# Cross-attention: the transposes, shifts and output projection of a chunk behind both blocks of scores, not between them

### What is the reference?

```python
q = x @ Wq.T + bq;  k = context @ Wk.T + bk;  v = context @ Wv.T + bv
q, k, v = (u.reshape(B, -1, 16, 16).transpose(0, 2, 1, 3) for u in (q, k, v))
attn = softmax(einsum('bhtd,bhcd->bhtc', q, k) / sqrt(16), axis=-1)
out = einsum('bhtc,bhcd->bhtd', attn, v)
return out.transpose(0, 2, 1, 3).reshape(B, T, D) @ Wo.T + bo
```

### What was edited?

In chunks that aren't mixed, the pieces come behind the second list on TensorE, in the order of the banks and of the drains. ScalarE drains a chunk's pieces behind all four of its exponentials; before, it drained them between the second and the third. Mixed chunks keep their order.

```diff
@@ drain_order
     if is_mixed(chunk):
         return [first[1], second[1], first[0], second[0], pieces[0]]
-    return first + pieces + second
+    return first + second + pieces
@@ TensorE, loop over the chunks
                             n = woven(b, g, c, 0, n, first)
+                            n = woven(b, g, c, 1, n, second)
                             for i in range(len(pieces)):
                                 fill(b, n + i, g)
-                            n = woven(b, g, c, 1, n + len(pieces), second)
+                            n += len(pieces)
@@ ScalarE, loop over the chunks (now behind the loop over the pairs)
-                            if is_mixed(PLANS[b][g][c]):
-                                if pair == 1:
-                                    n += len(drain_order(PLANS[b][g][c]))
-                                    drain(b, n - 1, g)
-                                continue
-                            for item in [item for part in PLANS[b][g][c][2 * pair:2 * pair + 2] for item in part]:
-                                if item[0] in BY_ACT:
-                                    drain(b, n, g)
-                                n += 1
+                        for item in drain_order(PLANS[b][g][c]):
+                            if item[0] in BY_ACT:
+                                drain(b, n, g)
+                            n += 1
```

### What does the profiler show before the change?

How to read it: one execution, slowest core, us unless ns; L and a number is a source line. 1 busy time by engine, 2 the same in 40 slices (tenths; PEclk the granted TensorE clock), 3 DMA queues, 4 the chain that set the end, 5 groups by cost and what they waited for, 6 DMA issues and landing times. The chain is left out here.

```text
span 1900.5 us, 38671 instructions
## 1 busy us (share of the span) xinstructions
PE 1760.5 (93%) x13810; PEld 1054.4 (55%) x13810; DVE 1436.6 (76%) x2973; ACT 1193.5 (63%) x2503; POOL 545.2 (29%) x654
## 2 busy tenths in 40 slices
PE   6898865899999999999999999999999999789999
PEld 5777754446545645654654664564565332457875
DVE  5888772788888888888888889888888892384355
ACT  4333321278877877877887787887788776525541
POOL 2101101423133143224413314223331000046675
PEclk9999977599999999999999999999999996699999
DMA  6000007505431730731533263073063100245564
GB/s 201 2 2 1 2 6 176 88 2 112 85 70 63 134 70 2 164 80 24 121 77 70 78 119 70 24 160 79 8 127 85 21 1 1 92 135 155 177 191 129
DMA packets 67436, 152.29 MB, mean 80 GB/s; under 512 B 12384, under 2 KB 39008, under 8 KB 67104
## 3 DMA queue, kind: packets, MB, share of 16 engines
q1 hardware_dynamic: 60432, 131.20, 29.8%
q0 software_dynamic: 6816, 18.62, 3.7%
HBM read 95.82 MB, written 53.23 MB: 78 GB/s over the span
## 5 line engine op out<-in xcount | busy, mean ns | idle before, releaser
L1488 DVE TENSOR_REDUCE x_mx<-x_ps 128x1 f32<-128x512 f32 x1536 | 958.3, 683 | 177.4 <-PE x_ps L1096 112.2
L1380 ACT ACTIVATE x_probs<-x_ps 128x512 f32<-128x512 f32 (+1 forms) x1664 | 873.6, 600 | 292.7 <-PE x_ps L1240 292.5
L1240 PE MATMUL x_ps<-x_qst,x_kst 50*128 50x512 f32 (+1 forms) x1664 | 625.3, 449 | 22.1 <-ACT x_probs L1380 21.7
L1222 PE MATMUL x_ps<-x_probs,x_vst 128*17 128x512 f32 (+1 forms) x3328 | 452.0, 616 | 6.4 <-ACT x_ou L1357 4.5
L1240 PEld LDWEIGHTS x_ps<-x_qst,x_kst 50*128 50x128 f32 (+1 forms) x1664 | 277.9, 185 | 118.3 <-ACT x_probs L1380 98.2
L1096 PE MATMUL x_ps<-x_kst,x_qst 48*128 48x512 f32 x826 | 316.7, 416 | 1.6
L1174 PE MATMUL x_ps<-x_kst,x_qst 48*128 48x512 f32 x710 | 271.2, 476 | 17.9 <-ACT x_kp L1331 11.1
L1174 PEld LDWEIGHTS x_ps<-x_kst,x_qst 48*128 48x128 f32 x710 | 118.6, 195 | 183.8 <-DVE x_mx L1488 136.1
L1096 PEld LDWEIGHTS x_ps<-x_kst,x_qst 48*128 48x128 f32 x826 | 153.8, 186 | 11.4 <-DVE x_mx L1488 10.4
L2026 POOL DMA_INDIRECT f_xt<-rows_x,f_ids x78 | 78.1, 1001 | 250.0 <-DVE f_ids L2203 212.0
L1414 POOL TENSOR_TENSOR x_vst<-x_kp,x_bv 128x320 f32<-128x320 f32 x32 | 27.9, 870 | 359.0 <-ACT x_kp L1331 330.6
(11 more groups left out here) (254 smaller groups left out, 2849.4 us busy)
## 6 DMA issues: line engine op xcount, KB each, us to landing
x_kst<-k_parts SPq DMA_DIRECT2D x192, 200.1 KB, 8.6
k_parts<-x_kp SPq DMA_DIRECT2D x16, 1601.0 KB, 5.6
x_kp<-in_ctxT SPq DMA_DIRECT2D x8, 1601.0 KB, 7.7
x_qst<-q_parts SPq DMA_DIRECT2D x192, 64.0 KB, 2.4
sorted_y<-f_yt SPq DMA_DIRECT2D x26, 384.0 KB
q_parts<-x_qp SPq DMA_DIRECT2D x8, 1024.0 KB, 4.3
x_all<-in_x SPq DMA_DIRECT2D x8, 512.0 KB, 3.9
rows_x<-f_xn SPq DMA_DIRECT2D x8, 512.0 KB, 8.1
```

The source lines that it names most:

```text
L1222: m = pe.matmul(ps[32 * j:32 * j + HD + 1, PV, :], vst[g][0:w, q, j, :], probs[0:w, slot, :], start=q == 0, stop=q == SC - 1)
L1240: pe.matmul(ps[0:w, n % S_BANKS, :], kst[g][rows, pair, c * P:c * P + w], qst[g][rows, pair, :], start=True, stop=True).then_inc(s_filled, 1)
L1380: nc.scalar.activation(probs[0:w, s % (2 * GH), :], ps[0:w, s % S_BANKS, :], ACT.Exp, scale=HD ** -0.5).then_inc(exp_done, 1)
L1488: nc.vector.tensor_reduce(out=mx[:, 2 * pair + half, t, i:i + 1], in_=o, axis=AX.X, op=ALU.max).then_inc(drained_v, 1)
```

### How fast was the old version?

| | us |
|---|---|
| median of 3 runs | 1888.65 (1883.42 to 1906.93) |
| the profiled execution | 1902.39 |
| its span | 1900.5 |
| TensorE (PE) busy | 1760.5, 93% of the span |
| VectorE (DVE) busy | 1436.6, 76% |
| ScalarE (ACT) busy | 1193.5, 63% |
| GpSimd (POOL) busy | 545.2, 29% |

### Faster or slower?

Run time went up by 1.9%.

The changed kernel took 1930.38 us in the median (1918.70 to 1933.35, four runs), beside 1887.23 us for the kernel before; the ratio is 1.0193, with a 95% interval of 1.0143 to 1.0243. It is slower, by about twice the 1.0% that was forecast, and the time lies above the range of 1892 to 1920 us. With the 25 runs of the kernel before that accompanied the experiments, its median is 1894 us and the gap 36 us. The ratios leave out slow runs, those more than 1.5% above the fastest of their kernel, and the medians don't, so a ratio can differ from the quotient of its medians.

The account below looks back on a forecast made before the run. TensorE was taken to set the time, so only its idle time counts. 65 x 0.3 + 7 x 0.5 = 23 us, less some 4 us, gave 1908 us, 1.0% slower, between 1892 and 1920 us.

Parts of the forecast that it names:

- no work moved, TensorE's idle time decides: Cross-attention, eight batches: TensorE is busy 93% of the span, no work is added, so only its idle time counts.
- about 0.3 us for a chunk with shift, oT or xnT: Unmixed chunks: a piece behind both blocks no longer fills the fourth score's wait; 0.3 us more, about 65 chunks with first wo.
- the first wo chunk was priced like those: First output-projection chunk of a batch: counted among the about 65 chunks that lose 0.3 us each.
- 0.5 us for the second wo chunk: Second output-projection chunk: tails stand last, so its fourth score comes one product sooner; about 0.5 us for each of 7.
- the norm chunk was put at nothing: 31 norm chunks: the tails' eight matmuls in the first block keep the fourth score late enough; about nothing.
- the 4 us taken off: TensorE: one change between half-array and full-array work goes, and transposes run straight into the product with the values; some 4 us less.
- the sum of 19 us: Whole kernel: 65 x 0.3 + 7 x 0.5 = 23 us more, with some 4 us taken off.

### Why was the prediction right in its direction and wrong in its size?

**The main cause.** In 104 chunks the change moved transposes and projections from between the two blocks of scores to behind them. (oT, xnT and norm are transposes, shift turns the negated maxima into rows, and wo is the output projection, in two pieces a batch. Tails are the short last products of the maxima.) The scores use three PSUM banks in turn, so a chunk's fourth score needs the first exponential to be done; it starts 0.65 us behind the start of that exponential. Before the change the moved piece gave TensorE work in that time. Now TensorE waits for 0.24 us and does the piece later. A kernel with the whole change, but with the piece directly ahead of the fourth score, brought shift chunks from 2.96 back to 2.69 us and oT chunks from 3.21 back to 2.90 us, and took away 23.7 of the change's 33.0 us. Both are read at equal clock: from a fit of time against TensorE's mean granted clock over all runs, at a clock of 0.957 for every kernel. Its median of 1918 us, against 1894 before and 1930 for the change, understates that, as those runs had a clock of 0.949 and not 0.957.

**Right: no work moved, TensorE's idle time decides.** TensorE is busy for 1760.5 us before and after. Scores waited 87 times before and 158 times after.

**Right: about 0.3 us for a chunk with shift, oT or xnT.** The forecast took the 2.63 us of a chunk without a piece and added the piece, 3.22 us for oT. Measured were 3.21 us for oT and 3.22 for xnT. The growth was 0.27 us for a shift, and 0.30 and 0.32 for oT and xnT. These 59 chunks make 17 us.

**Wrong: the first wo chunk was priced like those.** The forecast put it among the chunks at 0.3 us. It grew from 4.24 to 5.17 us in the median. The timeline of the kernel after says what was missed:

```profile
875.85 0.50 PE L1240 MATMUL x_ps<-x_qst,x_kst 50*128 50x512 f32 x1 [0.24 <-ACT x_probs L1381]
...
876.95 1.99 PE L1205 MATMUL x_ps<-x_wo,x_oT 128*128 128x256 f32 x8 [0.60 <-DVE x_mx L1484]
```

Behind both blocks the piece is fifth in a rotation of four banks and needs the bank of the chunk's first maximum, and VectorE hasn't reduced that yet: it was busy for 1.08 us with a layer normalisation (L1473, from 875.22) and started this chunk's maxima only at 876.22. So wo waits 0.60 us for a bank, on top of the 0.24 us. Between the blocks it took a bank that had been filled in the chunk before. In six of the seven batches wo waits for this bank, for 3.8 us in total; in the seventh it doesn't wait, and there the chunk takes 4.56 us, 0.32 more than before, as forecast. With both wo pieces between the blocks again, the rest of the change kept, the kernel was 10.4 us faster at equal clock, and the forecast had 5.6 us for the same 14 chunks (7 x 0.3 + 7 x 0.5).

**Right: 0.5 us for the second wo chunk.** Its tails stand last, so the forecast had its fourth score wait with one product less ahead of it. It grew by 0.54 us, to 4.92. The traces bear the reason out: a chunk with its tails last and no piece takes 2.99 us and not 2.63, and with the 1.93 us of wo added that is 4.92.

**Wrong: the norm chunk was put at nothing.** The tails' eight matmuls were to keep its fourth score late enough. In the kernel after, the chunk reads:

```profile
904.47 2.06 ACT L1381 ACTIVATE x_probs<-x_ps 128x512 f32<-128x512 f32 x4 [0.44 <-PE x_ps L1240]
904.64 0.47 PE L1240 MATMUL x_ps<-x_qst,x_kst 50*128 50x512 f32 x1
...
905.12 0.18 PEld L1240 LDWEIGHTS x_ps<-x_qst,x_kst 50*128 50x128 f32 x1 [0.32 <-ACT x_probs L1381]
```

The fourth score starts 0.65 us behind the first exponential here too, and its weight load sat idle for 0.32 us until then. The tails hide part of that, not all: 0.14 us more for each of 31 chunks, 4.3 us.

**Wrong: the 4 us taken off.** The forecast expected a gain from one change less between half-array and full-array products and from the piece running straight into the product with the values. No run shows it: 2.63 us and the piece's 0.59 us make 3.22, and chunks with oT and xnT took 3.21 and 3.22.

So the sum of 19 us should have been 32: some 4 us more for the first wo, 4 for norm, and nothing taken off. That isn't the whole distance from 1908 to 1930 us. The forecast was laid on 1888.65 us, the median of three runs; the median of 26 runs of the same kernel is 1894 us, and its times go from 1874 to 1911 us with the clock. Of the 42 us between 1888.65 and 1930.38, the change makes 33, the low base some 6, and the clock and scatter of four runs the rest.

**A cause I had in view, and that fell.** In the trace of the changed kernel TensorE's clock was granted at half, 1.2 GHz, for 6.8 us at the start of each of batches 1 to 7, which made a norm chunk there take 5.3 us and not 3.2. The kernel before had such a stretch at only one batch start, but a stretch of 61 us in its last batch. With both wo pieces back between the blocks, and all else of the change kept, the trace had two such stretches, and with norm and shift alone moved four. Over all runs the change had a mean clock of 0.956 and the kernel before 0.957, worth 1 to 2 us: the clock spreads the times of every kernel here and isn't what made this one slower. The Trainium skill ("TensorE: Matmul & The Clock Gate", What's actually happening) states that the clock gate passes 1.2 or 2.4 GHz by how busy the array has been; the trace agrees with the two levels, and a chunk's eight products with the values took 1.9 us at half clock and 1.05 us at full. What in these kernels tips it stays open.

### What carries over to other kernels?

Where a buffer rotates, look for the instruction that comes back to it first, and place work that waits for nothing directly ahead of it: here a piece of 0.59 us cost 0.27 us there and its full length at the end of the chunk. A wait that repeats from chunk to chunk tells where that place is; the Trainium skill ("Perfetto Trace Analysis", Optimization Strategy) says that a gap repeating on the busiest engine can mean too few buffers for the next tile, and the 0.24 us at the fourth score of chunks that have nothing to put ahead of it fits that, though no run here had a fourth bank, so whether one would help isn't shown. When a piece moves, count anew which bank it gets and who still holds it, and compare kernels at equal granted clock before believing a difference under one per cent.

### What did the runs show that I had not expected?

- Draining the same pieces later on ScalarE, with TensorE's order unchanged, costs 14.8 us at equal clock: the next chunk's second maximum waits 0.24 us for the piece's bank. With the piece last in the rotation, as in the change, the chunks behind a piece are as long as before.
- The mean granted clock moves the time of one and the same kernel by 14.0 us for 0.01, over 0.946 to 0.970; around its line single runs scatter by 1.5 us (one standard deviation). Three of the four experiments had a lower mean clock than the kernel before (0.949 to 0.954 beside 0.957), without a cause that the traces name.
- The wait of a score was put down to VectorE 52 times, where the program lets it wait only for ScalarE; the constant 0.65 us from the first exponential's start told the true releaser.
